# Mamba outputs with channels on partitions: one scan for four states, products with spread C rows, the sum over states on TensorE

## The chip, the cores and the metric

The kernel runs on the 8 cores of one Trainium2 chip. Cores 0 to 3 are one die, 4 to 7 the other. The metric is the device time in microseconds of the slowest core. No core talks to another: two cores share one of the four sequences and do the same work on it up to the last block, of whose 512 tokens each computes half.

## The reference

Four blocks in a row on `x` (4 x 512 tokens x 256) with a context of 64 tokens: a cross attention with feed-forward (L0), a self attention, cross attention and gated feed-forward (L1), four Mamba layers over the context and the tokens (L2, 64 + 512 = 576 positions), and a transformer block (L3). All is float32. The change is in L2 and, in a small part, in the first attention stage of L0. What matters of a Mamba layer:

```python
xi = silu(causal_conv4(xi) + cb)                   # 512 channels e
dt, Bm, Cm = split(xi @ xp_w.T, [16, 32])          # 16 + 16 + 16 columns
dt = softplus(dt @ dtp_w.T + dtp_b)
dA  = exp(dt[..., None] * A)                       # (position, channel e, state s), 16 states
dBu = dt[..., None] * Bm[:, :, None, :] * xi[..., None]
h = dA[t] * h + dBu[t]                             # the scan over positions t
y[t] = einsum('es,s->e', h, Cm[t])                 # the sum over the states
y = (y + xi * Dp) * silu(z);  out = y @ op_w.T
```

## The kernel before

Everything is hand-placed: each engine has its own list of instructions, written as one Python function per engine, and waits on counters that the other engines raise at named steps (`"{g} scan {n} {e}"`). A step's place in an engine's list is its place in time.

The kernel has three blocks: `a` (L0 and L1, and the context's prefix), `m` (L2) and `c` (L3). Tokens and features lie with features on the 128 partitions and positions along the row.

**Block m.** The 576 positions of a layer are cut into two *items*, the even one of 256 and the odd one of 320 columns, four layers, so 8 items `g`. An item is walked in 16 x 4 slots `q`: in the loop, the state work of item `g` stands beside the preparation of item `g + 1` (`prepare`: norm, input projection, convolution, x and dt projections, `u = dt * xi` on GpSimd) and the ending of item `g - 1` (gate, output projection, addition to `h`). Constants such as `YG`, `XI` or `U` say at which `q` each of these stands.

The state work, for each of the 16 states `n` and the 4 blocks `e` of 128 channels, with channels on the partitions:
- ScalarE, `decay`: exp(dt x A) into a PSUM bank (three banks `DECAY`).
- GpSimd, `state_input` (L2304): `db = u * B`, one instruction for a state and all four blocks (1024 or 1280 elements a partition), the B rows having been spread over all partitions by a DMA (`bb`, four states at a time, `chunk`).
- VectorE, `scan` (L2216): two scans of 2 x 256 columns for a state of an even item, four of 320 for an odd one, whose start value is the last column of the even item (`kept`, copied by ScalarE).
- TensorE, `turn` (L1849, L1851): each scanned state is transposed, so that positions lie on the partitions, into one of two banks (`TURNS`). C is then one number per partition.
- The sum over states of C x turned state: in part on VectorE (`add`, L2234, multiply and add from PSUM), in part scaled by ScalarE (`scaled`, L1966) and added by GpSimd (`add`, L2323).
- TensorE, `y_back` (L1776 to L1789): turns the sums back and adds the skip term xi x D, through a diagonal matrix. VectorE multiplies by the gate (`yg`, L2155).

SyncE's queue carries the DMAs in order: weights of the next layer, the B rows out to DRAM (`state_rows`) and back spread (`chunk`).

**Block a, first attention.** Eight units `u` (four tiles of queries, two groups of eight heads). VectorE takes row maxima and subtracts (`max0`, `shift0`) for all eight, then row sums and reciprocals (`total0`, `inverse0`) for all eight; ScalarE does the eight exponentials and after them the eight copies of turned weights (`flipped`); GpSimd normalises (L1430); TensorE turns each unit (`flip0`) and after the eighth multiplies by the values, two products of four matmuls each.

Of the kernel before, what the change touches and what calls it, by code (L numbers as in the profile page):

```python
# [19 lines left out]
P = 128  # L20
# [3 lines left out]
T = 512  # L24
# [85 lines left out]


def tiles_of(g):

    return range(-(-width(g) // P))


def tile(g, t):

    return slice(t * P, min((t + 1) * P, width(g)))


def rows_of(g, t):

    return min(P, width(g) - t * P)
# [128 lines left out]
def build(nc, known, x_in, ctx_in, cst_in, w0_in, w1a_in, w1b_in, v0_in, w2_in, v2_in, w3_in, v3_in, own_in, out):  # L253
# [3 lines left out]
    with stack:  # L257
# [584 lines left out]
        with ExitStack() as mem:  # L842
# [80 lines left out]
            with nc.Block() as block:  # L923
# [20 lines left out]
                def _(pe):  # L944
# [69 lines left out]

                    before()
# [6 lines left out]
                    for b, a in turns:  # L1022
# [14 lines left out]
                        if b is None:  # L1037
                            keys2(0)
                            values2(0, 0)
                            values2(0, 1)  # L1040
# [7 lines left out]
                        for k in range(8):  # L1048
# [12 lines left out]
                        if a is not None:  # L1061
                            pe.wait_ge(act_done, pr.act.at(f"{a} x0 flipped 7"))
                            for g in range(2):
                                product(f"{a} x0 o {g}", pr.dve, f"{a} x0 o {g} out",
                                        [(slice(0, T), vbd0(a)[:, g, hp, :], pt0(a)[:, g, hp, :], hp == 0, hp == 3)
                                         for hp in range(4)])
# [98 lines left out]
                def _(act):  # L1165
# [22 lines left out]
                    for b, a in turns:  # L1188
# [11 lines left out]
                        if a is not None:  # L1200
                            for u in range(8):
                                act.wait_ge(dve_done, pr.dve.at(f"{a} x0 shifted {u}"))
                                nc.scalar.activation(weights0(u), weights0(u), ACT.Exp)\
                                    .then_inc(act_done, pr.act.step(f"{a} x0 exp {u}"))
                            if a == 0:
                                keys2(0)
                            for u, (qt, g) in enumerate(units0):
                                act.wait_ge(pe_done, pr.pe.at(f"{a} x0 t {u}"))
                                nc.scalar.activation(pt0(a)[:, g, :, qt * P:(qt + 1) * P],
                                                     st.full(f"{a} x0 t {u}").rearrange("p (h t) -> p h t", h=4), ACT.Copy)\  # L1210
# [1539 lines left out]
```

## Time and profile before

| | us |
|---|---|
| median of 3 runs (1156.0 to 1213.5) | 1158.5 |
| the profiled execution | 1153.4 |
| its span on the slowest core, core 5 | 1151.6 |
| spans of all cores | 1146.4 to 1151.6 |
| busy: PE, PEld, DVE, ACT, POOL | 926.0, 622.1, 725.3, 631.7, 625.8 |
| mean granted clock, dies 0 and 1 | 0.909, 0.910 of full speed |

PE is TensorE's matmuls, PEld its weight loads, DVE VectorE, ACT ScalarE, POOL GpSimd. A record of an instruction reaches from its issue to its end; time in which it stands waiting for something other than a semaphore is inside the record. A float32 matmul leaves two records, a transpose one. Busy time is an average over three very different stretches, so the windows are to be read first.

### The profile page before, as it was taken

The page shows a single profiled execution, that of the slowest core. Times are in us where ns is not written, and L with a number is a line of the kernel's source. Part 1 is how long each engine was busy: PE and PEld are TensorE (multiplying, and loading weights), DVE is VectorE, ACT ScalarE, POOL GpSimd, SP SyncE. Part 2 cuts the span into 40 slices and gives each one's busy share as a digit, 9 for nine tenths or more (in the row PEclk, how much of TensorE's full clock was granted, in tenths as well). Part 3 has the DMA queues.
Part 4 walks back from the last instruction along what each step waited for, and adds up shares of the span by engine and source line. Part 5 has one row for each costly group of instructions (what it writes and reads, how often), then busy time and mean ns, then how long its engine had stood idle before and what let it go on. Part 6 is the DMA issues. An engine that isn't in the chain of part 4 may idle for free. (4 is left out here: it accounts for less than half of the span.)

```text
span 1151.6 us, 13881 instructions; the slowest of 8 cores (1146.4 to 1151.6 us)
## 1 busy us (share of the span) xinstructions
PE 926.0 (80%) x4468; PEld 622.1 (54%) x4468; DVE 725.3 (63%) x1125; ACT 631.7 (55%) x1372; POOL 625.8 (54%) x480
## 2 busy tenths in 40 slices
PE   6889999989689568878788787787877976767867
PEld 3444445544534246566566665666655664555445
DVE  3411078751532018889877889778987799936641
ACT  2242344422312158958869578786886876624622
POOL 0300034420200139899988998889988899812410
PEclk9899999999799887979899798998989988788979
DMA  9403000000000311120110201102011011030000
GB/s 297 152 1 109 1 1 1 1 1 1 1 0 1 102 38 36 42 80 24 38 56 24 98 24 37 56 25 97 23 39 55 24 46 42 1 119 1 1 1 9
DMA packets 22103, 49.00 MB, mean 43 GB/s; under 512 B 2064, under 2 KB 18960, under 8 KB 20496
## 3 DMA queue, kind: packets, MB, share of 16 engines
q1 hardware_dynamic: 22032, 48.13, 12.8%
q8 instruction: 36, 0.59, 0.2%
q14 instruction: 35, 0.29, 0.1%
HBM read 47.71 MB, written 0.41 MB: 42 GB/s over the span
## 5 line engine op out<-in xcount | busy, mean ns | idle before, releaser
L2304 POOL TENSOR_TENSOR m_db<-m_u,m_bb 128x1024 f32<-128x1024 f32 (+1 forms) x128 | 335.7, 2630 | 3.9 <-DVE m_hh L2216 3.5
L1938 ACT ACTIVATE psum<-m_dt,m_am 128x256 f32<-128x256 f32 (+1 forms) x512 | 244.1, 497 | 58.2 <-DVE m_hh L2216 54.9
L1851 PE MATMUL psum<-cst,m_hh 128*128 128x128 f32 (+1 forms) x1152 | 183.9, 303 | 109.7 <-DVE m_hh L2216 64.6
L1851 PEld LDWEIGHTS psum<-cst,m_hh 128*128 128x128 f32 (+1 forms) x1152 | 142.6, 152 | 154.0 <-DVE m_hh L2216 82.8
L2216 DVE TENSOR_TENSOR_SCAN m_hh<-psum,m_kept,m_db 128x320 f32<-128x320 f32 x256 | 212.6, 868 | 19.0 <-ACT psum L1938 12.6
L2323 POOL TENSOR_TENSOR m_y_pool<-m_y_pool,m_ys 128x512 f32<-128x512 f32 x116 | 147.2, 1270 | 49.5 <-ACT m_ys L1966 48.9
L2216 DVE TENSOR_TENSOR_SCAN m_hh<-psum,m_db 128x512 f32<-128x512 f32 x128 | 151.9, 1211 | 24.0 <-ACT psum L1938 16.5
L837 POOL TENSOR_SCALAR a_pr<-a_pr,a_ri 128x512 f32<-128x512 f32 x64 | 43.5, 692 | 161.7 <-DVE a_ri L646 161.7
L2234 DVE SCALAR_TENSOR_TENSOR m_yt<-psum,m_bc,m_yt 128x512 f32<-128x512 f32 x144 | 105.8, 735 | 17.3 <-PE psum L1851 16.1
L1966 ACT ACTIVATE m_ys<-psum,m_bc 128x512 f32<-128x512 f32 x116 | 78.4, 675 | 29.0 <-PE psum L1849 24.7
L1707 PE MATMUL psum<-m_xn,k_shared 128*128 128x256 f32 (+1 forms) x256 | 82.5, 472 | 6.8 <-DVE m_xn L2174 6.8
L636 DVE TENSOR_REDUCE a_mx<-psum 128x2 f32<-128x1024 f32 x32 | 39.0, 1220 | 63.8 <-PE psum L586 63.8
L687 ACT ACTIVATE a_pr<-psum,a_mx 128x512 f32<-128x512 f32 x64 | 43.4, 684 | 55.2 <-DVE a_mx L636 55.2
L1707 PEld LDWEIGHTS psum<-m_xn,k_shared 128*128 128x128 f32 x256 | 55.5, 228 | 22.6 <-DVE m_xn L2174 7.3
L1733 PE MATMUL psum<-k_shared 128*128 128x256 f32 (+1 forms) x256 | 67.0, 407 | 0.9 <-issue 0.9
L1733 PEld LDWEIGHTS psum<-k_shared 128*128 128x128 f32 x256 | 47.0, 189 | 13.7 <-issue 1.8
L428 DVE SCALAR_TENSOR_TENSOR h<-psum,a_v,h 128x512 f32<-128x512 f32 x8 | 6.0, 750 | 66.5 <-PE psum L325 60.4
L596 PEld LDWEIGHTS psum<-cst,a_pr 128*128 128x128 f32 x256 | 27.9, 143 | 32.0 <-DVE a_slots L669 16.4
L1849 PE MATMUL psum<-cst,m_hh 128*64 128x128 f32 x256 | 42.7, 321 | 0.0
L2400 POOL MEMSET m_consts<- 128x1 f32 x1 | 0.1, 98 | 78.1 <-POOLq L281 78.1
L596 PE MATMUL psum<-cst,a_pr 128*128 128x128 f32 x256 | 38.3, 284 | 4.5 <-POOL a_pr L837 3.9
L669 DVE COPY a_slots<-psum 128x512 f32<-128x512 f32 x64 | 40.7, 676 | 1.7 <-PE psum L596 1.7
(302 smaller groups left out, 1581.7 us busy)
## 6 DMA issues: line engine op xcount, KB each, us to landing
m_bb<-b_rows SPq DMA_DIRECT2D x16, 640.0 KB, 4.3
m_bb<-b_rows SPq DMA_DIRECT2D x16, 512.0 KB, 3.9
k_shared<-w_in SPq DMA_DIRECT2D x4, 1376.0 KB, 7.5
a_w1a<-w1a_in SPq DMA_DIRECT2D x1, 4096.0 KB, 32.5
a_region<-w1b_in SPq DMA_DIRECT2D x1, 3072.0 KB, 13.1
a_slots<-w1b_in SPq DMA_DIRECT2D x1, 2048.0 KB, 15.2
a_region<-w_in SPq DMA_DIRECT2D x1, 2048.0 KB, 20.6
m_wb<-w_in SPq DMA_DIRECT2D x4, 512.0 KB, 3.6
```

Of the source, the lines that this page charges most:

```text
L596: mm = nc.tensor.transpose(b[:, kt * P:(kt + 1) * P], self.pr[:, u % 6, kt * P:(kt + 1) * P], ident)
L687: nc.scalar.activation(self.pr[:, u % 6, :], self.full(f"{name} s {u}"), ACT.Exp, bias=self.nm[:, u % 8:u % 8 + 1], accum_out=self.smh[:, ...
L837: nc.gpsimd.tensor_scalar(self.pr[:, u % 6, :], self.pr[:, u % 6, :], self.rih[:, u % 8:u % 8 + 1], 1.0, ALU.mult, ALU.mult)\
L1707: mm = nc.tensor.matmul(full(job)[0:m, 0:w], lhs, rhs, start=k == 0, stop=k == n - 1)
L1733: mm = nc.tensor.matmul(full(f"{g} conv {e}")[:, 0:w], taps[:, layer_of(g) % 2, e, k, :], xc[:, g % NI, e, k:k + w], start=k == 0, stop=k ...
L1851: mm = nc.tensor.transpose(rows, state[:, tile(g, t)], ident)
L1938: nc.scalar.activation(decays(g, n, e), dt[:, g % 2, e, 0:w], ACT.Exp, scale=am[:, layer_of(g) % 2, e * DS + n:e * DS + n + 1])\
L1966: nc.scalar.activation(dst, full(f"{g} ht {n} {t}"), ACT.Identity, scale=bc[:, g % 2, t, at:at + 1], bias=0.0)\
L2216: nc.vector.tensor_tensor_scan(part(hh, (DS * g + n) % HH, w, es[0], es[-1] + 1), bank(DECAY[k % len(DECAY)])[:, 0:len(es) * w], part(db, ...
L2234: nc.vector.scalar_tensor_tensor(y, full(f"{g} ht {n} {t}")[0:r, :], c, y, ALU.mult, ALU.add)\
L2304: nc.gpsimd.tensor_tensor(part(db, (DS * g + n) % DB, w, 0, NE).rearrange("p (e w) -> p e w", e=NE), us[:, g % 2, :, 0:w], bb[:, at % 2, n ...
L2323: nc.gpsimd.tensor_tensor(y, y, ys[:, ring_of[g, n, t] % YS, :], ALU.add)\
```

## The change

In block m the scanned states are no longer turned. Four states of one channel block make a *group* `k`, 16 groups an item. ScalarE writes the four decays of a group side by side into SBUF (`da`, two slots) rather than PSUM. GpSimd's `state_input` now makes the inputs of four states for one block. One scan runs over all four states (1024, or 4 x 321 elements): in an odd item a column stands ahead of each state, in which the decay is zero (dt is a huge constant there) and the input is the kept value (`seed`, on ScalarE), so that the state starts anew; in an even item the first column does that with its decay of zero. A second DMA spreads the C rows as the B rows are spread. The scanned group is multiplied by C (`multiply`), for groups 0, 3, 6, 9 and 12 on GpSimd, for the other eleven on VectorE, into the group's own slot of `db` (now five slots). TensorE multiplies the four products by the identity and adds them up in one PSUM bank for each channel block, on top of the skip term (`skip`, `gather`), two or three steps behind the scan. The gate reads that bank. The slots `q` of the side work move by up to six.

In block a, `total0` and `inverse0` follow `shift0` by three units instead of coming last; ScalarE's copies are mixed with its exponentials; the second cross attention's keys and values are projected among the scores; and the first of the two value products comes before the last two turns.

Its core (indentation cut by 12; lines taken away are shown in the kernel's listing above):

```diff
+        def weigh0(a, g):
+            pe.wait_ge(act_done, pr.act.at(f"{a} x0 flipped {NT * g + NT - 1}"))
+            product(f"{a} x0 o {g}", pr.dve, f"{a} x0 o {g} out",
+                    [(slice(0, T), vbd0(a)[:, g, hp, :], pt0(a)[:, g, hp, :], hp == 0, hp == 3)
+                     for hp in range(4)])
...
                 if a is not None and k < 7:
                     flip0(a, k)
+                if a is not None and k == 5:
+                    weigh0(a, 0)
             if b is not None:
...
                         shift0(a, u - 1)
-                for u in range(9):
-                    if u < 8:
-                        total0(a, u)
-                    if u:
-                        inverse0(a, u - 1)
+                    if 3 <= u < 11:
+                        total0(a, u - 3)
+                    if u >= 4:
+                        inverse0(a, u - 4)
...
+SET = 4
+bb, cc = sb("bb", [P, 2, SET, WC]), sb("cc", [P, 2, SET, WC])
+DB, HH, DA = 5, 3, 2
+db = sb("db", [P, DB, SET * (WC + 1)])
+hh = sb("hh", [P, HH, SET * (WC + 1)])
+da = sb("da", [P, DA, SET * (WC + 1)])
...
+GROUPS = NE * DS // SET
+LAST = GROUPS - 1
+BY_POOL = (0, 3, 6, 9, 12)
+BEHIND, POOL_BEHIND = 2, 3
...
+            if at >= 2:
+                sp.wait_ge(dve_done, pr.dve.at(last_multiplied(i, j, False)))
+                sp.wait_ge(pool_done, pr.pool.at(last_multiplied(i, j, True)))
+            sp.dma_start(cc[:, at % 2, :, 0:w],
+                         rows[g % 2][DS + SET * c:DS + SET * c + SET, 0:w].unsqueeze(0).to_broadcast([P, SET, w]))\
+                .then_inc(c_loaded[at % 2], 16)
...
+        def gather(g, k):
+            w, e = width(g), block_of(k)
+            if k < NE:
+                skip(g, e)
+            pe.wait_ge(*((pool_done, pr.pool.at(f"{g} hc {k}")) if by_pool(k) else (dve_done, pr.dve.at(f"{g} hc {k}"))))
+            for j in range(SET):
+                mm = nc.tensor.matmul(bank(YSUM[e])[:, 0:w], ident, part(db, DB, g, k)[:, j, :],
+                                      start=False, stop=k >= GROUPS - NE and j == SET - 1)
+            mm.then_inc(pe_done, pr.pe.step(f"{g} y {k}"))
+        def outputs(i):
+            for behind, pool in ((POOL_BEHIND, True), (BEHIND, False)):
+                if 0 <= i - behind < len(steps):
+                    g, k = steps[i - behind]
+                    if by_pool(k) == pool:
+                        gather(g, k)
...
-            nc.scalar.activation(decays(g, n, e), dt[:, g % 2, e, 0:w], ACT.Exp,
+            if j == 0:
+                if GROUPS * g + k >= DA:
+                    i, m = earlier(g, k, DA)
+                    act.wait_ge(dve_done, pr.dve.at(f"{i} scan {m}"))
+                if seeded(g):
+                    seed(g, k)
+            nc.scalar.activation(states(da, DA, g, k)[:, j, :], dt[:, g % 2, e, 0:row(g)], ACT.Exp,
                                  scale=am[:, layer_of(g) % 2, e * DS + n:e * DS + n + 1])\
...
+        def seed(g, k):
+            if GROUPS * g + k >= DB:
+                i, m = earlier(g, k, DB)
+                act.wait_ge(pe_done, pr.pe.at(f"{i} y {m}"))
+            act.wait_ge(act_done, pr.act.at(f"{g - 1} keep {k}"))
+            nc.scalar.activation(states(db, DB, g, k)[:, :, 0:1], kept_of(k), ACT.Copy)\
+                .then_inc(act_done, pr.act.step())
...
+        def scan(g, k):
+            dve.wait_ge(act_done, pr.act.at(f"{g} da {k} {SET - 1}"))
+            dve.wait_ge(pool_done, pr.pool.at(f"{g} db {k}"))
+            if GROUPS * g + k >= HH:
+                i, m = earlier(g, k, HH)
+                dve.wait_ge(*((pool_done, pr.pool.at(f"{i} hc {m}")) if by_pool(m) else (dve_done, pr.dve.at(f"{i} hc {m}"))))
+                if not last_of(i):
+                    dve.wait_ge(act_done, pr.act.at(f"{i} keep {m}"))
+            nc.vector.tensor_tensor_scan(group(hh, HH, g, k), group(da, DA, g, k), group(db, DB, g, k),
+                                         0.0, ALU.mult, ALU.add).then_inc(dve_done, pr.dve.step(f"{g} scan {k}"))
+        def multiply(g, k):
...
-                    add(*steps[i - 1 - ADD_AT[t] // NE], t)
+            at = 4 * g + k // NE
+            dve.wait_ge(c_loaded[at % 2], 16 * (at // 2 + 1))
+            dve.wait_ge(dve_done, pr.dve.at(f"{g} scan {k}"))
+            nc.vector.tensor_tensor(part(db, DB, g, k), part(hh, HH, g, k), cc[:, at % 2, :, 0:width(g)], ALU.mult)\
...
+        def state_input(g, k):
...
+            w, e, at = width(g), block_of(k), 4 * g + k // NE
+            if e == 0:
...
-            nc.gpsimd.tensor_tensor(part(db, (DS * g + n) % DB, w, 0, NE).rearrange("p (e w) -> p e w", e=NE), us[:, g % 2, :, 0:w],
-                                    bb[:, at % 2, n % 4, 0:w].unsqueeze(1).to_broadcast([P, NE, w]),
-                                    ALU.mult).then_inc(pool_done, pr.pool.step(f"{g} db {n}"))
+            if GROUPS * g + k >= DB:
+                i, m = earlier(g, k, DB)
+                pool.wait_ge(pe_done, pr.pe.at(f"{i} y {m}"))
+            nc.gpsimd.tensor_tensor(part(db, DB, g, k), us[:, g % 2, e, 0:w].unsqueeze(1).to_broadcast([P, SET, w]),
+                                    bb[:, at % 2, :, 0:w], ALU.mult).then_inc(pool_done, pr.pool.step(f"{g} db {k}"))
+        def multiply(g, k):
+            at = 4 * g + k // NE
+            pool.wait_ge(c_loaded[at % 2], 16 * (at // 2 + 1))
+            pool.wait_ge(dve_done, pr.dve.at(f"{g} scan {k}"))
+            nc.gpsimd.tensor_tensor(part(db, DB, g, k), part(hh, HH, g, k), cc[:, at % 2, :, 0:width(g)], ALU.mult)\
+                .then_inc(pool_done, pr.pool.step(f"{g} hc {k}"))
```

## Rows read from the trace of the kernel before

**Rows 1.** windows: span, us, then busy us (instructions) of PE, PEld, DVE, ACT, POOL

```profile
705.40:852.10 146.70, 117.52 (x632) 90.62 (x631) 124.05 (x169) 112.15 (x241) 131.96 (x88) 0.91 0.15 47
...
430.00:1007.10 577.10, 454.26 (x2403) 349.72 (x2403) 494.75 (x665) 437.30 (x943) 521.25 (x326) 0.88 0.13 43
```

**Rows 2.** `u` on GpSimd: one start from the order of time, then line L2369

```profile
705.37 2.36 POOL L2369 TENSOR_TENSOR m_u<-m_dt,k_xi 128x1024 f32<-128x1024 f32 x1
...
L2369 POOL TENSOR_TENSOR m_u<-m_dt,k_xi x4: 2339/2354/2357, 425.1 to 852.1; 128x1024 f32<-128x1024 f32 x4
...
L2369 POOL TENSOR_TENSOR m_u<-m_dt,m_xi x4: 2882/2883/2884, 479.8 to 920.0; 128x1280 f32<-128x1280 f32 x4
```

**Rows 3.** scan line L2216: shortest, median, longest ns, first and last start

```profile
L2216 DVE TENSOR_TENSOR_SCAN m_hh<-psum,m_kept,m_db x256: 851/872/887, 490.4 to 1006.1; 128x320 f32<-128x320 f32 x128
...
L2216 DVE TENSOR_TENSOR_SCAN m_hh<-psum,m_db x128: 1194/1214/1227, 430.1 to 929.6; 128x512 f32<-128x512 f32 x128
```

**Rows 4.** VectorE's groups by form

```profile
L2234 DVE SCALAR_TENSOR_TENSOR m_yt<-psum,m_bc,m_yt 128x512 f32<-128x512 f32 x144 | 105.8, 735 | 17.3 <-PE psum L1851 16.1
...
L1298 DVE TENSOR_TENSOR a_slots<-a_ksb,cst 128x512 f32<-128x512 f32 x2 | 1.3, 682 | 0.0
...
L2591 DVE TENSOR_TENSOR c_vbd<-k_v,cst 128x128 f32<-128x128 f32 x8 | 1.7, 286 | 0.0
...
L2180 DVE SCALAR_TENSOR_TENSOR m_xi<-psum,m_xi 128x320 f32<-128x320 f32 x16 | 7.8, 489 | 6.6 <-ACT psum L2024 6.6
...
L2160 DVE SCALAR_TENSOR_TENSOR h<-psum,h 128x256 f32<-128x256 f32 x8 | 3.2, 402 | 0.7 <-PE psum L1707 0.7
```

**Rows 5.** GpSimd's groups by form

```profile
L2304 POOL TENSOR_TENSOR m_db<-m_u,m_bb 128x1280 f32<-128x1280 f32 x64 | 185.3, 2902 | 0.4
...
L2304 POOL TENSOR_TENSOR m_db<-m_u,m_bb 128x1024 f32<-128x1024 f32 x64 | 150.5, 2357 | 3.5 <-DVE m_hh L2216 3.5
...
L2323 POOL TENSOR_TENSOR m_y_pool<-m_y_pool,m_ys 128x512 f32<-128x512 f32 x116 | 147.2, 1270 | 49.5 <-ACT m_ys L1966 48.9
...
L2351 POOL TENSOR_SCALAR k_shared<-cst,m_va 128x128 f32<-128x128 f32 x64 | 22.6, 374 | 0.0
```

**Rows 6.** TensorE's groups by form, first and last of the six removed

```profile
L1851 PE MATMUL psum<-cst,m_hh 128*128 128x128 f32 x1024 | 160.2, 302 | 80.8 <-DVE m_hh L2216 64.6 <-ACT m_ys L1966 14.5 <-ACT m_y_pool L1966 0.8
...
L1789 PE MATMUL psum<-m_fold,m_y_pool 128*128 128x64 f32 x32 | 5.3, 248 | 0.0
```

**Rows 7.** order of time, end of the loop: start us, length us, engine, what

```profile
1006.13 0.87 DVE L2216 TENSOR_TENSOR_SCAN m_hh<-psum,m_kept,m_db 128x320 f32<-128x320 f32 x1
...
1017.62 4.53 PE L1707 MATMUL psum<-m_yg,m_wb 128*128 128x320 f32 x16
...
1022.18 0.49 DVE L2160 SCALAR_TENSOR_TENSOR h<-psum,h 128x320 f32<-128x320 f32 x1 [0.59 <-PE psum L1707]
```

**Rows 8.** ScalarE's groups by form, its largest of turned states

```profile
L1966 ACT ACTIVATE m_ys<-psum,m_bc 128x512 f32<-128x512 f32 x116 | 78.4, 675 | 29.0 <-PE psum L1849 24.7 <-PE psum L1851 4.3
```

**Rows 9.** order of time at 37 to 43 us, then line L1430 of GpSimd

```profile
36.90 3.05 POOL L1430 TENSOR_TENSOR a_pr<-a_pr,a_ri 128x512 f32<-128x512 f32 x3
...
38.98 2.05 DVE L1314 TENSOR_TENSOR a_kv<-a_ksb,cst 128x1024 f32<-128x1024 f32 x1
...
39.90 3.03 POOL L1430 TENSOR_TENSOR a_norm<-a_norm,a_ri 128x512 f32<-128x512 f32 x2
...
L1430 POOL TENSOR_TENSOR a_norm<-a_norm,a_ri x2: 1040/1535/2030, 39.9 to 41.9; 128x512 f32<-128x512 f32 x2
```

**Rows 10.** two in-place forms of VectorE: line L2267, and the group of L419

```profile
L2267 DVE TENSOR_SCALAR k_ln<-k_ln,k_v x2: 1268/1284/1301, 968.1 to 969.3; 128x192 f32<-128x192 f32 x2
...
L419 DVE TENSOR_SCALAR k_ln<-k_ln,k_v 128x160 f32<-128x160 f32 x4 | 1.0, 302 | 0.0
```

**Rows 11.** order of time, end of the first attention stage

```profile
33.90 6.05 POOL L1430 TENSOR_TENSOR a_pr<-a_pr,a_ri 128x512 f32<-128x512 f32 x6 [33.06 <-DVE a_ri L1343]
...
44.84 9.35 PE L950 MATMUL psum<-a_slots 128*128 128x512 f32 x16 [0.69 <-ACT a_slots L1209]
```

More of the change, by code:

```diff
@@ L1061, in _ @@
                         if a is not None:
[L1062 to L1066, printed above, removed]
+                            weigh0(a, 1)
                         if n is not None:
@@ L1571, in build @@
             alone = range(NE * DS)
-            def last_tile(g):
-                return tiles_of(g)[-1]
-            def part(buffer, slot, w, e, end=None):
-                return buffer[:, slot, e * w:(e + 1 if end is None else end) * w]
-            def decays(g, n, e):
-                k, w = scan_of[g, n, e], width(g)
-                at = w * (e - scans[k][2][0])
-                return bank(DECAY[k % len(DECAY)])[:, at:at + w]
-            def paired(g, t):
-                return rows_of(g, t) < P
@@ L1608, in build, with seeded, row, group @@
-            ring_of = {u: k for k, u in enumerate(pool_units)}
-            def last_turn(g, n):
-                t = last_tile(g)
-                return f"{g} ht {n if turned(g, n, t) else n + 1} {t}"
-            def last_by_pool(g, t):
-                return max(m for m in range(DS) if by_pool(g, m, t))
+            def seeded(g):
+                return 1 if g % NI else 0
+            def row(g):
+                return width(g) + seeded(g)
+            def group(ring, depth, g, k):
+                return ring[:, (GROUPS * g + k) % depth, 0:SET * row(g)]
@@ new lines, in states, with part, block_of, first_state @@
+            def states(ring, depth, g, k):
+                return group(ring, depth, g, k).rearrange("p (n w) -> p n w", n=SET)
+            def part(ring, depth, g, k):
+                return states(ring, depth, g, k)[:, :, seeded(g):row(g)]
+            def block_of(k):
+                return k % NE
+            def first_state(k):
+                return SET * (k // NE)
+            def by_pool(k):
+                return k in BY_POOL
+            def earlier(g, k, by):
+                return divmod(GROUPS * g + k - by, GROUPS)
@@ L1619, in at_z, with last_multiplied, steps_of @@
+            def last_multiplied(g, quarter, pool):
+                k = max(k for k in range(NE * quarter, NE * quarter + NE) if by_pool(k) == pool)
+                return f"{g} hc {k}"
+            def steps_of(g, e):
+                return dt[:, g % 2, e, seeded(g):row(g)]
             def at_z(times, alone_times, g, j):
                 return alone_times[j] if g == 0 else times[j]
-            def due(i, e, at):
-                k = i - 1 - at // NE
-                return 0 <= k < len(steps) and at % NE == e
@@ new lines, in skip @@
+                    def skip(g, e):
+                        w = width(g)
+                        if g:
+                            pe.wait_ge(dve_done, pr.dve.at(f"{g - 1} yg {e}"))
+                        nc.tensor.matmul(bank(YSUM[e])[:, 0:w], skips[:, layer_of(g) % 2, e, :], xi[g % 2][:, e, 0:w],
+                                         start=True, stop=False).then_inc(pe_done, pr.pe.step(f"{g} skip {e}"))
+                    def gather(g, k):
[7 more added lines that the diff above has]
+                        mm.then_inc(pe_done, pr.pe.step(f"{g} y {k}"))
```

437 lines of the change are left out of this document (111 added, 326 removed).

## The prediction

> **What bounds the kernel now.** I read the views in this order: the cores, to see that all eight run alike; the windows, to see where the time lies; the groups of each engine, for prices; and then single stretches in order of time, for how engines disturb each other. The time falls into three stretches: attention and feed-forward up to the first scan at 430 us, the Mamba loop of 577.1 us, and the last 144.5 us. The change is nearly all in the loop. One steady layer (an even item of 256 columns and an odd one of 320) takes 146.7 us from one start of the scan inputs `u` to the next [rows 1, 2]; in it GpSimd is busy 132.0 us, VectorE 124.1, TensorE 117.5 and ScalarE 112.2 [rows 1]. So no engine has much slack, and GpSimd is the fullest. The loop works only because VectorE and GpSimd run side by side: their busy times together are 1016 us in 577 us of loop. The reader is to see what makes that possible. Every scan takes its decays from PSUM, so only one of its two tensors lies in SBUF; the scans keep to 851 to 887 ns and 1194 to 1227 ns over the whole loop, while GpSimd is nearly always running [rows 3]. The y sums on VectorE read PSUM and one SBUF tensor too.
>
> **The change, part by part.** *Scans.* Before, 256 of 320 columns and 128 of 512. After, one per group of four states: 64 of 1024 elements and 64 of 4 x 321 = 1284, both tensors in SBUF. No row shows such sizes. Between 320 and 512 elements the price grows by (1214 - 872)/192 = 1.78 ns an element; going on at that slope from 1.214 us gives 2.13 and 2.59 us, while full proportion to the 512 gives 2.43 and 3.04 [rows 3]. The two forms differ also in how the start value is given, so the slope is a floor; I take the middle, 2.28 and 2.81: 64 x (2.28 + 2.81) = 325.8 us. The Trainium skill (DVE: opcode table, instruction layouts, handler registers and perf-mode slots, section 6) says that the built-in scan runs at half throughput; with the 0.96 GHz of its page VectorE: DVE Perf Modes that is 2.08 ns an element, and added to our 512-element row it would give 2.28 and 2.82.
>
> *Products with C.* Eleven of sixteen groups are multiplied on VectorE, five on GpSimd. An SBUF product of 512 elements takes 682 ns on VectorE and one of 128 takes 286 [rows 4], 1.03 ns an element, so 1024 cost 1.21 us and 1280 cost 1.47: 44 x (1.21 + 1.47) = 117.9 us. They replace 144 y sums of 735 ns (105.8 us) [rows 4]. On GpSimd a product of the same size is the present state input, 2.36 and 2.90 us [rows 5]: 20 of each, 105.2 us, in place of 116 sums of 1.27 us (147.2) [rows 5]. The state inputs themselves stay: same elements, other order.
>
> *TensorE, ScalarE, DMA.* Turning the states and y goes: six groups from 160.2 down to 5.3 us, 268.5 together, 67 a layer [rows 6]. In come four identity products a group. Eight products of 320 columns take 4.53 us (two records each) [rows 7], so four cost 2.26 us, and by columns 1.81 for 256: 16 x 4.07 = 65 us a layer. TensorE stays where it is. ScalarE loses the scaling of turned states (78.4 us in its largest group) [rows 8] and gains 64 seeds of four elements. SyncE's queue gets a C broadcast behind each B broadcast, and the wait of that DMA for the products of two quarters ago stands before the next B broadcast and before the weights of the next layer; those products are done a quarter of an item before the rows are needed, 146.7/8 = 18 us at today's pace. None of this is dearer than what it replaces, and I cost it at nothing while VectorE and GpSimd cover it; without that cover TensorE would be bound at about 117 us a layer.
>
> *The new wait that isn't in the code.* All scans and all VectorE products now read two SBUF tensors, while GpSimd reads SBUF in everything it does. The trace has one meeting of that kind [rows 9]. VectorE's 1024-element product of two SBUF tensors is issued at 38.98 us, while GpSimd's third product of a run ends at 36.90 + 3.05 = 39.95. It lasts 2047 ns, against the 1.21 worked out above, and ends at 41.03. GpSimd's next product, from 39.90, lasts 2030 ns where the one behind it takes 1040 and three before it took 3.05 us together, and ends at 41.93. So neither is slowed down in proportion: the one that was running keeps its speed, the other stands still until it is done. That is one after the other, not side by side. The hand-over hides a little: 41.03 - 39.95 = 1.08 against 1.21, and 41.93 - 41.03 = 0.90 against 1.04, 0.13 to 0.14 us each. A second form is seen in the closing part: two VectorE updates in place with 192 elements take 1268 and 1301 ns where 160 elements take 302 [rows 10]. The Trainium skill (SBUF — State Buffer, Who interferes with whom) states the rule for every VectorE instruction with two SBUF inputs, scans among them, against a GpSimd instruction that reads SBUF: an exclusive lock held for the whole instruction.
>
> *The sum.* What must go one after the other in the loop: VectorE 325.8 + 117.9 = 443.7; GpSimd 126 state inputs (335.8 - 2 x 2.36 = 331.1; two precede the loop), products with C 105.2, seven `u` (4 x 2.88 + 3 x 2.35 = 18.6) [rows 2, 5], 60 taps and skips of three layers at 374 ns, 22.4 [rows 5]: 477.3. Together 921.0 us. Some 449 instructions hide 0.13 us each: -58, so 863. VectorE's other work (gates, norms; ten groups from 7.8 down to 3.2 us, 57.5 together, about 50 in the loop [rows 4]) reads one SBUF tensor and can lie beside GpSimd, unless GpSimd has just reached the end of its lead: it may be three groups ahead, because a state input waits for the y sum in its slot. I expose a third, +17, and add 10 for the waits at the eight item borders. Loop 890 us, +313. GpSimd runs ahead of the scans in either case, so neither waits for the other's data much; what they wait for is the turn.
>
> *The first attention stage.* Normalising now starts after the fourth row maximum rather than after all eight. Before, GpSimd starts at 33.90 and the value product runs from 44.84 to 54.19, 4.7 us a half [rows 11]. After, VectorE's order still ends near 38.4, the first half of the product needs the bank that the masked values free near 39.0 and runs to 43.7, the last two turns and copies take 1.8, and the second half ends near 50.2: -4 us (bounds 0 and -7).
>
> *The end of the loop.* From the end of the last scan (1006.13 + 0.87 = 1007.00) to the last addition to h (1022.18 + 0.49) it takes 15.7 us [rows 7]. After: product 1.5, four sums 2.3, gate 0.5, output products 4.5, addition 0.5, some 0.5 of waits: 9.8. That is -6.
>
> The profiled execution took 1153.4 us. 1153.4 + 313 - 4 - 6 = 1456, and the median of the runs lies 5.1 above that execution: 1461, given as 1460.
>
> **The rivals.** *Only the products take turns, not the scans.* For: the row of the meeting is a product, and no scan with two SBUF tensors is in the trace. Against: what changes for the scan is the same, where its second tensor lies. Then a layer is bound by GpSimd's 119 plus VectorE's 30 of products, 149, or by VectorE with a wait of up to one GpSimd instruction at each of 22 products (1.3 to 2.6 us): 152 to 180. At 166 the loop is 664, and the kernel 1153.4 + 87 - 10 + 5 = 1235.
>
> *No turn-taking at all, the other side.* The meeting at 39 us would be chance. For: VectorE needs 111 + 12 = 123 us a layer, GpSimd 119 (instead of 132), TensorE 117. With the 14.7 us that the fullest engine idles today [rows 1], a layer takes 132 to 148, middle 141: loop 564, the kernel 1153.4 - 13 - 10 + 5 = 1135. It decides only if an SBUF product beside GpSimd keeps its 1.21 us. Against: both engines' records of the meeting fit to 0.1 us.
>
> *The change saves where it says, and turns are short.* If a blocked engine got in between the parts of a long instruction, the loop would lie between the two, 700 to 850 us, and the kernel at 1270 to 1415. Nothing in the trace shows an instruction cut in that way: the running one ended with its run of three at 3.05 us.
>
> **How the numbers follow.** Forecast 0.86; only products 0.05; no turns 0.04; short turns 0.05. The likeliest gives 1460. Low end: scans at the floor (-24), the side work fully hidden (-17), no border waits (-10), attention -7 (-3): 1406. High end: nothing hidden at hand-overs (+58), side work fully exposed (+33), scans in full proportion (+24) would be 1575; these will not all come together, and I take 1545. The range 1405 to 1545 leaves the rivals out, 0.14, and little more. Two per cent, 23 us, is about what a measurement of this kernel can tell from no change. Slower by over 2% is 0.96, the forecast, the products and the short turns together. No turns gives 1135, which is 2% below 1158.5, so its 0.04 is split: faster by over 2% 0.02, within 2% 0.02.
>
> **What would show it.** In the changed profile the scans should last far longer than 2.3 and 2.8 us on average (near 5, the wait being inside the record), and so should GpSimd's products (2.36 and 2.90 now, then above 4); VectorE and GpSimd both look over 90% busy in the loop; a layer takes about 223 us between two `u`; waits for semaphores in the loop stay small; TensorE and ScalarE fall to about half busy. If scans stay at 2.3 and 2.8, the first or second rival holds. A timeline stretch should show ends of one engine where the other's instruction begins to make way. The first attention stage should end 4 us earlier. I would be wrong if the scan reads its second tensor without taking the turn, or if GpSimd's broadcasts hold it for only part of their time.

## The result, and the profile after

The changed kernel took 1491.5 us (median of 4 runs, 1483.8 to 1538.2) beside 1157.3 us for the kernel before (4 runs, 1154.7 to 1213.5): ratio 1.287, 95% interval [1.278, 1.296]. The forecast was 1460, with a range of 1405 to 1545. In some executions the cores of one die show a lower granted clock and take longer; the medians count them, the ratios and intervals do not. The profiled execution took 1486.4 us; its spans are 1472.7 to 1484.6 us, core 0 being the slowest. The loop, from the start of the first scan to the end of the last, is 921.5 us on core 0 (425.4 to 1346.9), as much on core 4, and 909 to 912 us on the other six; before it was 575 to 577.

The windows of two layers, from one `u` to the next (span, then busy us and instructions of PE, PEld, DVE, ACT, POOL; granted clock, DMA share, GB/s), answer to [rows 1]:

```profile
641.00:872.75 231.75, 151.35 (x467) 102.35 (x465) 183.87 (x86) 92.56 (x222) 174.35 (x68) 0.79 0.15 49
872.75:1102.80 230.05, 150.12 (x472) 101.89 (x472) 186.11 (x87) 92.59 (x222) 176.23 (x69) 0.82 0.16 50
```

A layer takes 231 us where it took 146.7, and no engine is full: VectorE is busy for 80% of it and GpSimd for 76%, with fewer instructions than before. The groups by form (busy us, mean ns | idle before) tell what they are busy with, against [rows 3 to 5]:

```profile
L2093 DVE TENSOR_TENSOR_SCAN m_hh<-m_da,m_db 128x1284 f32<-128x1284 f32 x64 | 274.2, 4288 | 84.4 <-ACT m_da L1864 33.7 <-POOL m_db L2176 32.6 <-issue 14.4
L2093 DVE TENSOR_TENSOR_SCAN m_hh<-m_da,m_db 128x1024 f32<-128x1024 f32 x64 | 218.1, 3412 | 88.4 <-ACT m_da L1864 77.2 <-POOL m_db L2168 8.8 <-POOL m_db L2176 2.4
L2103 DVE TENSOR_TENSOR m_db<-m_hh,m_cc 128x1280 f32<-128x1280 f32 x44 | 116.2, 2642 | 0.0
...
L2168 POOL TENSOR_TENSOR m_db<-m_u,m_bb 128x1280 f32<-128x1280 f32 x64 | 243.3, 3809 | 47.3 <-PE psum L1743 40.6 <-DVE m_db L2103 6.1
L2168 POOL TENSOR_TENSOR m_db<-m_u,m_bb 128x1024 f32<-128x1024 f32 x64 | 221.5, 3470 | 94.2 <-PE psum L1743 84.5 <-DVE m_yg L2051 9.4
L2176 POOL TENSOR_TENSOR m_db<-m_hh,m_cc 128x1280 f32<-128x1280 f32 x20 | 81.5, 4076 | 0.0
...
L2202 POOL TENSOR_SCALAR k_shared<-cst,m_va 128x128 f32<-128x128 f32 x64 | 41.5, 671 | 0.0
```

The state input, which has the same elements as before, went from 2.36 and 2.90 us to 3.47 and 3.81 [rows 5]; a tap went from 374 to 671 ns. VectorE now idles 173 us before the scans, mostly for ScalarE's decays. The order of time around 1040 us shows why the records are long:

```profile
1038.39 5.72 POOL L2168 TENSOR_TENSOR m_db<-m_u,m_bb 128x1280 f32<-128x1280 f32 x2
...
1041.37 5.43 DVE L2093 TENSOR_TENSOR_SCAN m_hh<-m_da,m_db 128x1284 f32<-128x1284 f32 x1 [3.79 <-issue]
1044.07 5.20 POOL L2176 TENSOR_TENSOR m_db<-m_hh,m_cc 128x1280 f32<-128x1280 f32 x1
...
1047.10 3.52 DVE L2103 TENSOR_TENSOR m_db<-m_hh,m_cc 128x1280 f32<-128x1280 f32 x1
...
1049.23 4.14 POOL L2168 TENSOR_TENSOR m_db<-m_u,m_bb 128x1280 f32<-128x1280 f32 x1
```

Read the ends. GpSimd's two inputs end at 1044.11, at their old pace of 2.9 us each. VectorE's scan, issued at 1041.37, ends 2.69 us after that, at 1046.80. GpSimd's product, issued at 1044.07, ends 2.47 us after the scan, at 1049.27; VectorE's product ends 1.35 us after that, at 1050.62; GpSimd's next input 2.75 us later. The two engines take turns, and each record holds the other's turn. Some 15 us earlier another kind of idling is seen:

```profile
1023.16 2.67 POOL L2176 TENSOR_TENSOR m_db<-m_hh,m_cc 128x1280 f32<-128x1280 f32 x1
...
1025.96 2.90 DVE L2093 TENSOR_TENSOR_SCAN m_hh<-m_da,m_db 128x1284 f32<-128x1284 f32 x1 [8.82 <-POOL m_db L2176]
...
1028.78 0.39 DVE L2056 SCALAR_TENSOR_TENSOR h<-psum,h 128x256 f32<-128x256 f32 x1
...
1029.27 0.72 ACT L1902 ACTIVATE m_xn<-h 128x256 f32<-128x256 f32 x2 [15.42 <-DVE h L2056]
1030.00 1.91 ACT L1864 ACTIVATE m_da<-m_dt,m_am 128x321 f32<-128x321 f32 x4
```

The scan waits 8.8 us until GpSimd's product has freed its slot of `hh`. The addition to h stands behind the scan on VectorE; ScalarE's squares wait 15.4 us for that addition; and the next decays stand behind the squares. The rows of waits (us in total, times, longest) sum this up for the whole kernel:

```profile
DVE m_hh L2093 <- ACT m_da L1864: 111.0, 41, 8.1
...
DVE m_hh L2093 <- POOL m_db L2176: 35.0, 4, 13.0
...
POOL m_db L2168 <- PE psum L1743: 125.1, 40, 10.7
...
PE psum L1743 <- DVE m_db L2103: 139.1, 46, 6.0
PE psum L1743 <- POOL m_db L2176: 109.7, 14, 23.4
```

The end of the loop, against [rows 7]: from the end of the last scan (1344.12 + 2.82 = 1346.94) to the end of the last addition to h (1358.65) it takes 11.7 us, before 15.7.

```profile
1344.12 2.82 DVE L2093 TENSOR_TENSOR_SCAN m_hh<-m_da,m_db 128x1284 f32<-128x1284 f32 x1
...
1346.87 2.86 DVE L2103 TENSOR_TENSOR m_db<-m_hh,m_cc 128x1280 f32<-128x1280 f32 x2
...
1353.66 4.47 PE L1680 MATMUL psum<-m_yg,m_wb 128*128 128x320 f32 x16
...
1358.16 0.49 DVE L2056 SCALAR_TENSOR_TENSOR h<-psum,h 128x320 f32<-128x320 f32 x1 [0.58 <-PE psum L1680]
```

The first attention stage, against [rows 11]. The cores start it up to 2 us apart, so I count from VectorE's first row maximum in it to the end of the last value product. Before, that is 31.2 to 31.9 us on the eight cores. After, it is 28.9 on six of them and 30.4 and 30.6 on the other two, cores 6 and 0. On core 0:

```profile
35.77 0.58 ACT L1156 ACTIVATE a_ksb<-psum 128x512 f32<-128x512 f32 x1
...
36.40 3.62 PE L935 MATMUL psum<-a_slots,a_norm 128*128 128x512 f32 x4 [2.53 <-ACT a_ksb L1156]
...
49.19 3.70 PE L935 MATMUL psum<-a_slots 128*128 128x512 f32 x8 [0.74 <-ACT a_slots L1199]
```

TensorE stands still for 2.53 us until ScalarE has copied the keys. Every core has that wait. On core 0 the four matmuls behind it take 3.62 us, on core 4 1.99. The windows behind the wait (core 0, then core 4) differ in their granted clock:

```profile
36.40:39.85 3.45, 3.45 (x5) 1.40 (x5) 1.42 (x5) 0.00 (x0) 2.66 (x3) 0.52 0.98 349
```

```profile
35.48:37.30 1.82, 1.82 (x4) 0.82 (x5) 1.42 (x5) 0.00 (x0) 1.60 (x2) 1.00 0.84 270
```

After the standstill TensorE ran at 0.52 of full speed on the one core (about the lower of its two levels, 1.2 GHz) and at full speed on the other.

### The profile page after: what moved, and what is told of

It reads as the page before. It is cut to its first block and busy times, and to the rows that moved or that the text cites. A ratio compares the mean times of both kernels' runs of the same rounds, so it can differ in the third digit from the quotient of the medians.

```text
span 1484.6 us, 11544 instructions; the slowest of 8 cores (1472.7 to 1484.6 us)
## 1 busy us (share of the span) xinstructions
PE 1057.3 (71%) x3832; PEld 670.2 (45%) x3832; DVE 983.0 (66%) x797; ACT 552.3 (37%) x1292; POOL 788.1 (53%) x404
## 5 line engine op out<-in xcount | busy, mean ns | idle before, releaser
L2093 DVE TENSOR_TENSOR_SCAN m_hh<-m_da,m_db 128x1024 f32<-128x1024 f32 (+1 forms) x128 | 492.3, 3850 | 172.9 <-ACT m_da L1864 111.0
L1743 PE MATMUL psum<-m_db,cst 128*128 128x320 f32 (+1 forms) x1024 | 363.9, 515 | 248.8 <-DVE m_db L2103 139.1
L2168 POOL TENSOR_TENSOR m_db<-m_u,m_bb 128x1024 f32<-128x1024 f32 (+1 forms) x128 | 464.7, 3640 | 141.5 <-PE psum L1743 125.1
L1743 PEld LDWEIGHTS psum<-m_db,cst 128*128 128x128 f32 x1024 | 242.0, 244 | 360.9 <-DVE m_db L2103 166.0
L1864 ACT ACTIVATE m_da<-m_dt,m_am 128x256 f32<-128x256 f32 (+1 forms) x512 | 240.2, 522 | 30.1 <-DVE m_hh L2093 28.7
L2103 DVE TENSOR_TENSOR m_db<-m_hh,m_cc 128x1024 f32<-128x1024 f32 (+1 forms) x88 | 222.2, 2526 | 0.0
L2176 POOL TENSOR_TENSOR m_db<-m_hh,m_cc 128x1024 f32<-128x1024 f32 (+1 forms) x40 | 150.4, 3759 | 0.0
L1922 ACT ACTIVATE k_shared<-psum 128x256 f32<-128x256 f32 (+1 forms) x32 | 13.0, 407 | 90.1 <-PE psum L1680 90.1
L1887 ACT ACTIVATE m_kept<-m_hh 128x4 f32<-128x4 f32 x64 | 12.9, 201 | 86.4 <-DVE m_hh L2093 86.3
L2202 POOL TENSOR_SCALAR k_shared<-cst,m_va 128x128 f32<-128x128 f32 x64 | 41.5, 671 | 0.0
```

What stands on the lines that cost most here:

```text
L1743: mm = nc.tensor.matmul(bank(YSUM[e])[:, 0:w], ident, part(db, DB, g, k)[:, j, :], start=False, stop=k >= GROUPS - NE and j == SET - 1)
L1864: nc.scalar.activation(states(da, DA, g, k)[:, j, :], dt[:, g % 2, e, 0:row(g)], ACT.Exp, scale=am[:, layer_of(g) % 2, e * DS + n:e * DS + ...
L2093: nc.vector.tensor_tensor_scan(group(hh, HH, g, k), group(da, DA, g, k), group(db, DB, g, k), 0.0, ALU.mult, ALU.add).then_inc(dve_done, p ...
L2103: nc.vector.tensor_tensor(part(db, DB, g, k), part(hh, HH, g, k), cc[:, at % 2, :, 0:width(g)], ALU.mult)\
L2168: nc.gpsimd.tensor_tensor(part(db, DB, g, k), us[:, g % 2, e, 0:w].unsqueeze(1).to_broadcast([P, SET, w]), bb[:, at % 2, :, 0:w], ALU.mult ...
L2176: nc.gpsimd.tensor_tensor(part(db, DB, g, k), part(hh, HH, g, k), cc[:, at % 2, :, 0:width(g)], ALU.mult)\
```

## The experiments

Loops are given from the start of the first scan to the end of the last; they rest on one profiled execution each, read on the core named or given for all eight.

**1. Where the decays stand.** The kernel before, with its decays written to SBUF; all else as it was.

```diff
+dk = sb("dk", [P, 3, BANK])
...
-return bank(DECAY[k % len(DECAY)])[:, at:at + w]
+return dk[:, k % len(DECAY), at:at + w]
...
-bank(DECAY[k % len(DECAY)])[:, 0:len(es) * w],
+dk[:, k % len(DECAY), 0:len(es) * w],
```

> The kernel before, with one thing changed: ScalarE writes the decays into three SBUF slots instead of three PSUM banks, so each scan reads two SBUF tensors; sizes, order and waits are the same. Turn-taking of any VectorE instruction with two SBUF inputs: the scans (364 us) and GpSimd's work in the loop (331 + 147 + 19 + 22 = 519 us) go one after the other, 884 us less some 80 hidden at hand-overs; loop 800 to 860 instead of 577 us, kernel 1380 to 1440 us, scan records well above 0.87 and 1.21 us. Only the products take turns, not scans: no product has two SBUF inputs here, kernel 1157 us within 10. The new kernel is slow for its sizes or waits, not for where the decays lie: 1157 within 10 as well.

Measured: 1411.1 us, ratio 1.218 [1.215, 1.221]; loop 833.8 us (core 3), where it was 577. The scan's line (shortest, median, longest ns; first and last start), against [rows 3]:

```profile
L2217 DVE TENSOR_TENSOR_SCAN m_hh<-m_dk,m_kept,m_db x256: 850/952/3589, 520.8 to 1264.8; 128x320 f32<-128x320 f32 x128
L2217 DVE TENSOR_TENSOR_SCAN m_hh<-m_dk,m_db x128: 1193/2250/3504, 432.2 to 1149.8; 128x512 f32<-128x512 f32 x128
```

The shortest are as short as ever, the longest hold a whole GpSimd instruction. One operand's place costs 254 us: the scan takes turns like the product. ScalarE's writing isn't the cause: a decay took it 559 and 498 ns in place of 526 and 467. That alone refutes the rival in which only products do.

**2. Fewer products on GpSimd.** The changed kernel with all sixteen products with C on VectorE (1.2 and 1.5 us there, 2.4 and 2.9 on GpSimd).

```diff
-BY_POOL = (0, 3, 6, 9, 12)
+BY_POOL = ()
```

> The changed kernel with all sixteen products with C on VectorE (GpSimd multiplies none). Turn-taking: the shared work falls by 40 products of 1.3 us less on VectorE, 52 us; loop 921 to about 875, kernel 1425 to 1460 us. Side-by-side engines with VectorE the fuller: it gains 54 us of work, kernel about 1540 us.

Measured: 1482.1 us, ratio 1.279 [1.276, 1.282]; loop 893 to 912 us, 903 in the mean of the eight cores, where the changed kernel has 914. Neither theory: the work that takes turns is 54 us less by its bare prices, and the loop fell by some 10. These are the waits (core 4):

```profile
POOL m_db L2167 <- PE psum L1742: 272.5, 79, 8.4
...
DVE m_hh L2092 <- ACT m_da L1863: 116.4, 37, 8.1
```

GpSimd's inputs had waited 125.1 us for TensorE's sums. The saving went into waits, which experiment 5 takes up.

**3. Everything on VectorE.** The state inputs as well, so that GpSimd only does side work.

```diff
-nc.gpsimd.tensor_tensor(part(db, DB, g, k), us, ...)
+nc.vector.tensor_tensor(part(db, DB, g, k), us, ...)
...
```

> As the last, and the state inputs u x B on VectorE too; GpSimd keeps only u, the taps and small things. Turn-taking: 326 + 172 + 172 us of VectorE's two-input work, 41 of GpSimd, some 50 of other VectorE work and some 60 of waits; loop 780 to 830, kernel 1330 to 1400 us, although one engine now does nearly all. Side by side: VectorE gains 226 us, kernel about 1700 us.

Measured: 1337.2 us, ratio 1.154 [1.151, 1.157]; loop 767 us (core 3), a little shorter than expected. One engine does all of it 150 us faster than the two together:

```profile
L2105 DVE TENSOR_TENSOR_SCAN m_hh<-m_da,m_db 128x1284 f32<-128x1284 f32 x64 | 181.4, 2835 | 42.0 <-ACT m_da L1863 41.7
L2105 DVE TENSOR_TENSOR_SCAN m_hh<-m_da,m_db 128x1024 f32<-128x1024 f32 x64 | 146.4, 2287 | 38.1 <-ACT m_da L1863 38.1
L2115 DVE TENSOR_TENSOR m_db<-m_hh,m_cc 128x1280 f32<-128x1280 f32 x64 | 95.5, 1494 | 0.0
L2093 DVE TENSOR_TENSOR m_db<-m_u,m_bb 128x1280 f32<-128x1280 f32 x64 | 95.1, 1486 | 0.0
...
L2205 POOL TENSOR_SCALAR k_shared<-cst,m_va 128x128 f32<-128x128 f32 x64 | 76.1, 1205 | 0.0
```

These are the bare prices: scans 2.29 and 2.84 us (2.28 and 2.81 in the forecast), products 1.21 and 1.49 (1.21 and 1.47). The one that now stands still is GpSimd's tap, 1205 ns against 374.

**4. GpSimd writes and does not read.** Experiment 2's kernel, in which GpSimd fills each input with 0.01 three times (2.9 and 3.5 us, where a multiplication took a bare 2.36 and 2.90) instead of multiplying; the product of u and B is left out.

```diff
-nc.gpsimd.tensor_tensor(part(db, DB, g, k), us, ...)
+for again in range(3):
...
+    nc.gpsimd.memset(part(db, DB, g, k), 0.01)
```

> The changed kernel with all products on VectorE, and each state input of GpSimd replaced by three memsets of the same slot, which write SBUF and read nothing; the product u x B is left out of the computation (the inputs of the scans are a constant). GpSimd stays busy for about 3 us a group. Turn-taking against GpSimd's reads: VectorE runs free, scans near 2.28 and 2.81 us, loop 326 + 172 + 50 and some 60 of waits, 600 to 640, kernel 1150 to 1230 us. Turn-taking against anything GpSimd does: about 1440 as with the products on VectorE. Long instructions slow by themselves: also about 1440.

Measured: 1298.8 us, ratio 1.121 [1.118, 1.125]; loop 723.2 us (core 0).

```profile
L2092 DVE TENSOR_TENSOR_SCAN m_hh<-m_da,m_db 128x1284 f32<-128x1284 f32 x64 | 181.7, 2839 | 99.0 <-ACT m_da L1863 49.0 <-issue 30.4 <-POOL m_db L2170 19.3
L2102 DVE TENSOR_TENSOR m_db<-m_hh,m_cc 128x1280 f32<-128x1280 f32 x64 | 94.8, 1483 | 0.0
...
L2170 POOL MEMSET m_db<- 128x1280 f32 x192 | 222.7, 1165 | 40.0 <-PE psum L1742 32.4
```

GpSimd spends 405 us writing, where the bare multiplications are 336, and VectorE's records have their bare length: what takes turns is a read of SBUF against two SBUF operands, not writing. The time was 69 us above the top of its expectation all the same: with hardly any turns left the scans still waited 134.6 us for decays.

**5. How far ahead the decays are.** Three decay slots in place of two, decays issued six states ahead instead of two; in the changed kernel and in the kernels of experiments 4, 2 and 3.

```diff
-DB, HH, DA = 5, 3, 2
+DB, HH, DA = 5, 3, 3
-LOOK = 2
+LOOK = 6
```

> The changed kernel with three decay slots instead of two and ScalarE issuing its decays one group earlier (six instead of two ahead). Turns plus coupling (the 58 us of loop beyond the shared work come from decays queued behind ScalarE's side work): loop 921 to 880 to 890, kernel 1440 to 1465 us, and VectorE's waits for decays (111 us) fall by more than half. Turns alone, ScalarE's lead doesn't matter: within 6 us of the changed kernel.

> The kernel whose GpSimd only writes its state inputs (three memsets each, the product u x B left out) and whose products are all on VectorE, with three decay slots and decays one group earlier. Coupling through ScalarE's and TensorE's queues set the 1299 us of that kernel: loop 723 to 600 to 640, kernel 1170 to 1230 us. Another bound (the sums on TensorE, the five input slots): loop stays above 690, kernel above 1265 us.

> All products with C on VectorE, three decay slots. The shared work is 870 us less some 50 hidden. If coupling ate the gain of moving the products, loop about 850, kernel 1405 to 1435 us. If not, as with two slots: 1475 to 1485 us.

> The changed kernel with the products with C and the state inputs all on VectorE (as in the run of 1337 us, whose loop was 766.7 us) and three decay slots in place of two, so that ScalarE's decays run one group further ahead. Nothing else is changed. Turn-taking with coupling (our theory): the records of scans, products and inputs stay near 2.84/2.29, 1.49/1.21 and 1.49/1.22 us, VectorE's waits for ScalarE's decays fall from 79.8 us to under 20, and the loop takes 715 to 740 us, the kernel 1280 to 1310 us. Rival (the rest of that loop is VectorE's own work and not the coupling): within 6 us of 1337.

| kernel | ratio without -> with the edit | loop, us, mean of eight cores |
|---|---|---|
| the change | 1.287 -> 1.251 [1.232, 1.270] (1465.8 us) | 914 -> 877 |
| written only | 1.121 -> 1.047 [1.034, 1.059] (1220.1 us) | 723 -> 633 |
| products on VectorE | 1.279 -> 1.222 [1.206, 1.238] (1430.5 us) | 903 -> 844 |
| all on VectorE | 1.154 -> 1.127 [1.125, 1.129] (1302.0 us) | 765 -> 731 |

In the changed kernel the wait of 111 us shrank to

```profile
DVE m_hh L2093 <- ACT m_da L1864: 18.0, 7, 9.4
```

and all four loops came where, or within 6 us of where, they were expected. The first kernel's time is a microsecond above its expectation. The last is the cleanest: on core 3 VectorE is busy for 694 of the loop's 730 us, so it is nearly full.

**6. The decays back in PSUM, in the new scheme.** The changed kernel with its decays in two PSUM banks and the old scans of one or two states; products with C, identity sums and C rows stay.

```diff
-nc.vector.tensor_tensor_scan(group(hh, ...), group(da, ...), group(db, ...), 0.0, ...)
+nc.vector.tensor_tensor_scan(group(hh, ...)[:, cols], bank(DECAY[s % 2])[:, 0:m * w],
+                             group(db, ...)[:, cols], kept[...] if g % NI else 0.0, ...)
```

> The changed kernel with its decays in two PSUM banks as in the kernel before: scans over two states with a start value, no seed column; the products with C, TensorE's sums and the transposed outputs stay as the change has them. Turn-taking by operands (our theory): a scan with one operand in PSUM runs beside GpSimd, its records fall to about 0.9 and 1.2 us where they were 3.4 and 4.3; what takes turns is VectorE's products (118 us bare) with GpSimd's 477 us, so the loop takes 610 to 740 us and the kernel 1190 to 1310 us. Rival (where the decays stand doesn't matter in the new scheme, the products and the coupling are the cost): 1450 to 1490 us.

Measured: 1276.4 us, ratio 1.105 [1.101, 1.109]; loop 695 to 705 us (cores 0 and 7). The changed kernel has 1.287: that is 0.18 of the time before, some 210 us. The old, smaller scans came back with the old place; bare, they are the dearer ones (360 us here, 328 in experiment 3), so the gain doesn't come from the sizes. The scans run beside GpSimd again, the products with C do not:

```profile
L2120 DVE TENSOR_TENSOR_SCAN m_hh<-psum,m_kept,m_db 128x320 f32<-128x320 f32 x256 | 208.7, 863 | 44.0 <-POOL m_db L2203 28.0 <-ACT psum L1881 15.9
...
L2131 DVE TENSOR_TENSOR m_db<-m_hh,m_cc 128x1280 f32<-128x1280 f32 x44 | 124.4, 2827 | 0.1
...
711.15 4.75 DVE L2120 TENSOR_TENSOR_SCAN m_hh<-psum,m_kept,m_db 128x320 f32<-128x320 f32 x6
...
712.82 5.73 POOL L2195 TENSOR_TENSOR m_db<-m_u,m_bb 128x1280 f32<-128x1280 f32 x2
```

The last two rows lie side by side for 3 us, and neither is longer for it. This kernel is the first rival made real (only the products take turns), priced at 1235 us with a loop of 664.

**7. The same, with all products on VectorE.**

```diff
-BY_POOL = (0, 3, 6, 9, 12)
+BY_POOL = ()
```

> The decays in two PSUM banks as in the run of 1276 us, and all sixteen products with C on VectorE, so GpSimd only multiplies state inputs. What takes turns is then 171.5 us of bare products with GpSimd's 340 + 41 us, 552 together. Theory A (at each product VectorE stands still for up to one GpSimd instruction, so its own line is what sets the loop): scans 360, products near 2.2 and 1.8 us in the record (256), other work and waits 60 to 90: the loop takes 670 to 710 us, the kernel 1240 to 1285 us. Theory B (the sum of what takes turns sets it, less hand-overs, with the same 100 us of coupling as in the run of 1276 us, whose shared work was 596 us and whose loop 700): the loop takes 620 to 655 us, the kernel 1190 to 1225 us.

Measured: 1323.0 us beside 1172.1 for the kernel before on the same chip. That makes a rough 1.129, without an interval, where experiment 6 has 1.105. The direction is safe: cores 4 to 7, with clocks of 0.89 to 0.90 in both, span 1300 to 1309 us here and 1263 to 1270 there. Loop 735 to 745 us. Both theories fell. GpSimd worked less, yet VectorE's products stayed long (2.60 and 1.98 us) and there were 40 more of them:

```profile
L2130 DVE TENSOR_TENSOR m_db<-m_hh,m_cc 128x1280 f32<-128x1280 f32 x64 | 166.3, 2599 | 0.1
...
POOL m_db L2194 <- PE psum L1760: 197.4, 64, 10.3
```

VectorE's four groups sum to 656 us (core 1), in experiment 6 to 575 (core 7). The nearer theory was that its own line sets the loop, but the products stood still for longer than expected (1.1 and 0.8 us each, with GpSimd busy only 57% of the loop), and 61 us of idling before the scans came on top. So the move puts 40 products on the fuller engine, 54 us bare and some 24 more of standing still; on GpSimd they had kept their bare 2.90 and 2.41 us beside scans that take no turn. VectorE is busy for 676 of 744 us of loop, after 607 of 705. Why a product met GpSimd so often isn't settled.

**8. The attention edits alone**, in the kernel before.

```diff
+    if b is None and j >= 5:
+        (keys2, lambda n: values2(n, 0), lambda n: values2(n, 1))[j - 5](0)
...
+if a is not None and k == 5:
+    weigh0(a, 0)
...
+if 3 <= u < 11:
+    total0(a, u - 3)
+if u >= 4:
+    inverse0(a, u - 4)
```

> The kernel before with the change of the first attention stage alone; the Mamba part is the old one. My forecast's term: 4 us less, 1150 to 1156 us, and the value product's second half ends near 50.2 us instead of 54.2. Rival: the stage is hidden behind the arrival of weights or behind VectorE, no difference within 1 us.

Measured: 1169.6 beside 1171.1 us, ratio 0.994 [0.987, 1.001]: nothing that can be told from no change. From the first row maximum to the end of the last value product it is 28.9 us on four cores and 30.4 to 30.6 on the other four. The two kinds are those of the changed kernel: with and without TensorE's slower clock behind its wait.

**9. The same, with the keys copied two exponentials earlier,** so that TensorE doesn't wait for them.

```diff
-if i == 6 and a == 0:
+if i == 4 and a == 0:
     keys2(0)
```

> The kernel before with the change's edits of the first attention block alone, and ScalarE's copy of the second half's keys issued two exponentials earlier. Theory (the edit's missing 3 us went to TensorE's 2.5 us wait for that copy, behind ScalarE's seventh exponential): TensorE's last value product of the block ends at 48.5 to 50 us where the changed kernel had 52.9 and the kernel before 54.2, and the kernel is 4 to 6 us faster than before. Rival (the end of this block is set by other work, the last exponentials themselves or the meeting of the cores): no more than 1.5 us faster than the kernel before.

Measured: 1150.4 beside 1155.3 us, ratio 0.995 [0.993, 0.997]. This is the one version here that is faster than the kernel before, by 5 us; that is clear of 1.000, though far less than 2%. Its TensorE and ScalarE in order of time:

```profile
32.20 0.58 ACT L1171 ACTIVATE a_ksb<-psum 128x512 f32<-128x512 f32 x1
...
34.81 1.88 PE L950 MATMUL psum<-a_slots,a_norm 128*128 128x512 f32 x4
36.53 1.04 PE L1012 MATMUL psum<-cst,a_pr 128*128 128x128 f32 x8
...
46.21 3.70 PE L950 MATMUL psum<-a_slots 128*128 128x512 f32 x8 [0.74 <-ACT a_slots L1214]
```

The wait is gone, and the stage takes 26.5 us on all eight cores: 5.0 less than before, 2.5 less than in the better cores of experiment 8. So the one wait cost 2.5 us, and 1.5 to 1.7 more where the clock fell behind it.

## Why the prediction was right, and where it was off

**The mechanism** held: turns, not throughput. On cores 0, 3, 4 and 7 of the changed kernel the time in which at least one of the two engines is inside an instruction that takes turns (VectorE's scans and products, GpSimd's reads of SBUF) adds up to 864 to 866 us of the loop; the forecast had 863. Experiment 1 shows it for scans, experiments 3 and 4 show that the length is in the meeting with GpSimd's reads and not in the new shapes, and 6 shows that the decays' place is what brought the scans into it. The Trainium skill (SBUF — State Buffer, Who interferes with whom) says that a VectorE instruction with two SBUF inputs contends with a GpSimd instruction that reads SBUF and not with one that only writes it; the changed kernel's records of 4288 and 2642 ns agree with the first half, experiment 4's of 2839 and 1483 ns with the second.

**The prices.** Scans 325.8 us forecast, 64 x (2.287 + 2.835) = 327.8 measured bare; VectorE's products 117.9 against 44 x (1.206 + 1.494) = 118.8. The hand-overs hide 0.14 to 0.15 us in three of the four in the stretch above, 0.43 in the fourth; 0.13 was taken, for 449 instructions. On core 0 only some 300 of them had the other engine to wait for. The total came out right all the same (924 us bare less 865, against 58) because the count was too high and the size too low, which is luck.

**The step that was mis-sized** is what lies beyond the shared 863 us. I put the side work at +17 and the item borders at +10, and forecast that waits for semaphores would stay small. It was 58 us on core 0 (921.5 - 863), 46 to 49 on the six faster cores, and the scans waited 111 us for decays. Experiment 5 names the cause of most of it: ScalarE was one group ahead, and any wait in its own queue (for h, for TensorE, for the scan that yields a seed or a kept value) held up the next decays. With one more slot the loop is 877, even below the forecast of 890. What is left of the coupling between the queues (100.2 us of GpSimd's waits for sums there) wasn't taken apart further.

**The sum** was made for 1456 and came to 1486.4; that the median lies 5.1 above that, as assumed, is chance. The loop gave +31.5, the attention stage +3 on core 0 (-1 instead of -4), the end of the loop +1.9 (-4.0 instead of -6: 11.7 us, not 9.8: the output product starts 3.9 us after the last product with C, where I had given the sums and the gate 2.8). These make 36, and the execution was 30 over: outside these steps core 0 took some 6 us less, before and after its loop, than core 5 had in the kernel before, which wasn't looked into.

**The attention step** failed in size: -2.6 us on the six better cores and -1 on the slowest, where -4 was forecast. It took the last two turns and copies as what comes late and overlooked ScalarE's copy of the keys, which the change had put behind the seventh exponential. Without that wait the stage gains 5.0, more than the 4 forecast.

**The rivals.** Only products: refuted by 1; as a price it was 41 us low (experiment 6: 1276 against 1235); the loop there is 695 to 705 us in place of 664, with 73 us of idling before the scans (core 7). No turns: refuted; and its price of 1135 was wrong even as a case. Experiment 4 is that case for VectorE, and its loop is 723, or 633 with three slots, not 564. The latter kernel takes 1.047 times the time before. It has 20 more products of each size on VectorE than the rival, 54 us of bare time; even if all of that came off, the rest would be at the time before and not 2% below it. So far as these runs show, the rival on the other side had no ground: it took each engine's load for the bound and left out what the queues wait for each other. Short turns: no instruction was cut in the rows read, and the loop lies above its 700 to 850 us.

**The signs to look for.** Scans near 5 us in the record: 3.4 and 4.3. GpSimd's products above 4: 3.4 and 4.1. Both engines over 90% busy: 80 and 76%. All but the longer of GpSimd's products fell short: what the records lack is in the waits. The layer took 231 us, not 223. TensorE, forecast at half busy, is at 65% (its clock is 0.79 to 0.82 of full speed here, where it was 0.91 [rows 1]), ScalarE at 40%. Whether the lower clock added to the waits wasn't tested.

## What to carry to other kernels

Before a second operand of a VectorE instruction moves from PSUM to SBUF, look at what GpSimd does at that time: if it reads SBUF, add the two engines' times for those instructions instead of taking the larger. Fewer and larger instructions do not help then, and moving GpSimd's share to the faster engine can. And where several in-order queues pass small buffers round, the sum of the work is not the time: look at how many groups ahead each producer is, behind which wait it stands, and try one more slot in that ring first.

## What the runs showed that was not expected

- A standstill of TensorE of 2.53 us was followed by 0.52 of the full clock on core 0 of the changed kernel and by 1.00 on core 4; of the same code four cores in eight went one way in experiment 8 and two in eight here.
- GpSimd's small instructions are hit hardest: a 128-element tap went from 374 ns to 671, and to 1205 and 1316 in the kernels with all on VectorE, where two-operand work fills VectorE's line. With the decays in PSUM (experiment 6) it takes 378.
- Two engines at work on one job were slower than one alone: 914 us of loop with GpSimd multiplying, 765 without (means of the eight cores).
- Taking work from GpSimd made a kernel slower (1.105 to 1.129, experiments 6 and 7) although GpSimd takes twice as long for it: there it stood beside scans that take no turn, and on VectorE it lengthened the fuller line.
